# Normalising the edge rows of layers one and three on ScalarE, in 16 instructions per unit

### Which function is being tuned?

```python
h = jnp.maximum(_layernorm(x, axis=-1), 0.0)        # input of layer one, and with the new x of layer three
# layers one and two
Qh, Kh, Vh = h @ wq, h @ wk, h @ wv                  # per node, 4 heads
Eh = edge_attr @ we                                  # per edge
score = exp(clip(sum(Kh[src] * Qh[dst] * Eh) / sqrt(DH), -5, 5))
h_attn = segment_sum(Vh[src] * score, dst) / (segment_sum(score, dst) + 1e-6)
h1 = layer_norm(h + (h_attn @ wo + bo), g1, be1)
h = layer_norm(h1 + relu(h1 @ w1 + b1) @ w2 + b2, g2, be2)
# layer three
scores = clip(sum(qk[dst] * qk[src]) / sqrt(64), -5, 5)
attn = softmax of scores over the edges of one dst
h = layer_norm(segment_sum(attn * v[src], dst) @ o_w.T + o_b + x)
```

### Which lines change?

GpSimd's `norm_x` is removed, with its helper `hold`, and so is the call of VectorE's `norm_x` in the edge stages. ScalarE gets a `norm_x` of its own: 16 activations (ReLU, scale from a column of `st0`) of 128x64, one for each group of 64 features, placed in its list behind `square0`. ReLU of the scaled value stands where VectorE took the maximum first and GpSimd left it out.

```diff
@@ gpsimd
-            def norm_x(ph, u):
-                g, h = 2 * GP, u.slot
-                hold(*x_rstd_ready.done(ph, u))
-                hold(*ends_in_psum.before(ph, u))
-                pool.tensor_tensor(out=N0[:, h, :, :], in0=XM[:, h, :, :],
-                                   in1=st0[:, h, 3, :].unsqueeze(2).to_broadcast([128, g, D]), op=ALU.mult
-                                   ).then_inc(x_normed.sem, 1)
             def edges(ph):
                 def body(at):
-                    if ph in RAW:
-                        for u in at(2):
-                            if u.n >= FIRST:
-                                norm_x(ph, u)
                     for u in at(-3):
                         scatter(ph, u)
@@ scalar, edges
+                def norm_x(u):
+                    h = u.slot
+                    w(act, x_rstd_ready.done(ph, u))
+                    w(act, rows_turned.done(*dense_of(ph)))
+                    w(act, ends_in_psum.before(ph, u))
+                    for g in range(2 * GP):
+                        ins = act.activation(N0[:, h, g, :], XM[:, h, g, :], ACT.Relu, scale=st0[:, h, 3, g:g + 1])
+                    ins.then_inc(x_normed.sem, 1)
...
                     if ph in RAW:
                         for u in at(3):
                             square0(ph, u)
+                        for u in at(2):
+                            norm_x(u)
                     if ph in FFN:
                         for u in at(-2):
                             turned_out(ph, u)
@@ vector, edges
-                    if ph in RAW:
-                        for u in at(2):
-                            if u.n < FIRST:
-                                norm_x(ph, u)
```

More of the change, by code:

```diff
@@ L35 @@
 EPS, ZEPS = 1e-5, 1e-6
-FIRST = 3
 LN_EXP_SET = 6
@@ L322, in build @@
         w_loaded, m_loaded, ones_set, prep = sem("w_loaded"), sem("m_loaded"), sem("ones_set"), sem("prep")
-        pool_set, passed = sem("pool_set"), sem("passed")
+        pool_set = sem("pool_set")
         w_turned, w_taken = sem("w_turned"), sem("w_taken")
@@ L610, in run @@
                         put(ph[1], u)
-                        if nxt in RAW and i + 2 < FIRST + 2:
+                        if nxt in RAW and i < 3:
                             load_x(nxt, Unit(i + 2))
@@ L647, in _ @@
             pool.drain().then_inc(prep, 1)
-            def hold(sem_, value):
-                pool.wait_ge(sem_, value)
-                pool.sem_inc(passed, 1)
             def gather(l):
@@ L1072, in norm_x @@
                 w(dve, x_rstd_ready.done(ph, u))
[L1074 to L1077, removed]
+                if ph in DENSE:
                     w(dve, rows_turned.before(ph, half(u, 1), 4) if ph in PAIRED else rows_turned.before(ph, u))
```

### What did one profiled run look like?

The page is one execution under the profiler, slowest core; times in us unless marked ns, Lnnn a source line. Parts: engine busy times, 40 slices in busy tenths (PEclk is TensorE's granted clock), DMA queues, the critical chain, the costliest instruction groups (busy, mean ns, idle before and its releaser), DMA issues.

```text
span 2899.3 us, 33802 instructions
## 1 busy us (share of the span) xinstructions
PE 2320.3 (80%) x10305; PEld 1044.2 (36%) x10305; DVE 2309.2 (80%) x3282; ACT 1972.3 (68%) x3798; POOL 1953.5 (67%) x1864
## 2 busy tenths in 40 slices
PE   1999999957888849999999698885677777367763
PEld 1333333324444413333333344442233333234441
DVE  4887888848999718888888478884899999588983
ACT  1998999955666628888888366663688888345552
POOL 5777777703777767777776046566777777768886
PEclk9999999988999969999999799997899999688776
DMA  5444444421222015556565232230677777322210
GB/s 62 129 145 145 147 142 148 133 96 60 69 70 67 28 62 174 188 193 197 188 199 187 93 98 90 89 93 29 184 233 233 231 236 228 109 92 72 72 61 30
DMA packets 190189, 369.76 MB, mean 128 GB/s; under 512 B 60334, under 2 KB 66742, under 8 KB 189942
## 3 DMA queue, kind: packets, MB, share of 16 engines
q1 hardware_dynamic: 123714, 310.65, 31.8%
q0 software_dynamic: 58016, 56.92, 9.2%
q10 hardware_dynamic: 8280, 0.03, 0.2%
HBM read 234.34 MB, written 135.80 MB: 128 GB/s over the span
## 4 chain that ended last, share of the span: by engine, by line
PE 49%; POOL 18%; DVE 14%; issue 11%; ACT 3%; DMA 3%; ACTq 1%; POOLq 1%; DVEq 0%; SPq 0%
POOL GB L661 13%; PE banks L1424 9%; PE banks L1416 8%; PE banks L1435 7%; PE banks L1431 6%; POOL out_dram L670 4%; PE banks L1443 4%; PE banks L1388 3%; PE banks L1378 3%; DVE S L1266 3%; PE banks L1405 2%; DVE NT L1098 2%; PE banks L1407 2%; PE banks L1356 1%; PE banks L1547 1%
## 5 line engine op out<-in xcount | busy, mean ns | idle before, releaser
L661 POOL DMA_INDIRECT GB<-in_x_dram,gidx x400 | 424.3, 1061 | 139.1 <-issue 139.1
L661 POOL DMA_INDIRECT GB<-normed,gidx x400 | 394.7, 987 | 130.9 <-issue 121.7
L661 POOL DMA_INDIRECT GB<-x,gidx x400 | 383.3, 958 | 130.8 <-issue 121.3
L1416 PE MATMUL banks<-SQ,mean 128*128 128x512 f32 x738 | 430.9, 667 | 5.0 <-ACT SQ L748 3.3
L753 ACT ACTIVATE LG<-banks,vec 128x512 f32<-128x512 f32 x369 | 251.9, 683 | 175.2 <-PE banks L1416 169.5
L670 POOL DMA_INDIRECT x<-OUT,sidx x200 | 208.6, 1043 | 234.5 <-DVE OUT L1141 168.8
L760 ACT ACTIVATE HID<-banks,vec 128x512 f32<-128x512 f32 x492 | 309.6, 681 | 52.6 <-PE banks L1424 45.8
L1098 DVE SCALAR_TENSOR_TENSOR NT<-banks,vec,R 128x512 f32<-128x512 f32 x369 | 274.5, 744 | 70.0 <-ACT R L755 69.8
L1424 PE MATMUL banks<-NT,w 64*128 64x512 f32 x984 | 282.3, 649 | 45.2 <-DVE N L1124 38.5
L748 ACT ACTIVATE SQ<-banks,vec 128x512 f32<-128x512 f32 x369 | 241.1, 685 | 72.3 <-PE banks L1407 39.6
L1443 PE MATMUL banks<-ident,ZT 128*128 128x128 f32 x1476 | 249.5, 294 | 42.6 <-ACT ZT L775 37.4
(11 more groups left out here) (150 smaller groups left out, 4704.1 us busy)
## 6 DMA issues: line engine op xcount, KB each, us to landing
X<-x SPq DMA_DIRECT2D x194, 256.0 KB
X<-in_x_dram SPq DMA_DIRECT2D x96, 512.0 KB
ends<-GB SPq DMA_DIRECT2D x75, 512.0 KB, 4.6
X<-ends SPq DMA_DIRECT2D x50, 512.0 KB
out_dram<-OUT SPq DMA_DIRECT2D x97, 256.0 KB
normed<-N SPq DMA_DIRECT2D x48, 512.0 KB
N<-normed SPq DMA_DIRECT2D x48, 512.0 KB
x<-OUT SPq DMA_DIRECT2D x48, 512.0 KB
```

The lines of the kernel that those rows point to most:

```text
L661: pool.indirect_dma_start(out=GB[:, slot, g, :], out_offset=None, in_=table[l][:, :], in_offset=bass.IndirectOffsetOnAxis(ap=gidx[:, u, g: ...
L1416: pe.matmul(in_variance(ph, u), mean[:, :], SQ1[:, u.slot, :], start=True, stop=True).then_inc(variance_ready.sem, 1)
```

### What were the times without the change?

| | us |
|---|---|
| time, median of 3 runs | 2896.74 (2891.95 to 2897.27) |
| the profiled execution's own time | 2901.14 |
| its span | 2899.3 |
| busy: PE, DVE, ACT, POOL | 2320.3, 2309.2, 1972.3, 1953.5 |

### What happened to the run time?

Slower: a run takes 1.2% more time than it did.

| | before | after |
|---|---|---|
| median | 2897.01 us (4 runs, 2891.95 to 2900.91) | 2934.20 us (4 runs, 2931.25 to 2937.82) |
| ratio, 95% interval | | 1.0125 [1.0108, 1.0142] |
| profiled execution, span | 2901.14, 2899.3 us | 2931.25, 2929.5 us |
| busy PE, DVE, ACT, POOL | 2320.3, 2309.2, 1972.3, 1953.5 | 2348.9, 2252.7, 2153.3, 1842.3 |

The change costs 1.25%. The spans of the two profiled executions are 30.2 us apart, the medians 37.2.

What follows compares the result with a forecast made beforehand. The prediction took VectorE, fed by ScalarE with almost no slack, to pace layer one, and GpSimd's scatters and issue time to fill layer three's chain: 2896.7 + 57 - 21 = 2933 us, 2905 to 2980 in 8 of 10 cases.

Steps and rivals of the forecast that it cites:

- Layer three: Layer three's edge stage: without the multiplication VectorE's list sets the pace, about 12.7 us; -1.0 us over 22 units, -21 us.
- Slack in layer one: Layer one's edge stage: ScalarE feeds VectorE's sum of output squares with 0.13 us to spare; 2.6 us later per unit, +57 us.
- Length of the block: ScalarE's 16 new activations in layer one: 0.21 to 0.23 us each, about 3.6 us together.
- TensorE's clock: Layer one's thinner stage: a lower granted clock would add time as well; no size given.
- the 1.28 us of the scan: VectorE's scan, without GpSimd's multiplication beside it: 1.28 us back, swallowed in layer one by the wait for ScalarE.
- The way to the other side: Activations overlap at 0.1 us each; layer one loses 0.6 us per unit, layer three gains 1.0: 2888 us; faster 0.09.
- The time given for 0.30 us each: ScalarE's new activations in layer one: if each took 0.30 us, the kernel would take about 2975 us.

### Why the prediction came out right in its total, with two terms off

**Main cause.** The kernel is 1.25% slower because ScalarE, which works through a fixed list, now has a block of 16 activations of 128x64 ahead of the instructions that VectorE waits for in layer one. The block takes 3.92 us per unit. With one activation of 1.07 us in its place, which leaves the scaling out, and all else of the change kept, a unit of layer one took 14.8 us instead of 18.2, and the kernel 2857 us where the kernel before the change took 2902 on the same chip. Layer three gives back 32 us of the 64 that layer one loses: there ScalarE's list has room for the block, and without GpSimd's multiplication VectorE's scan takes 1.24 us in place of 2.57.

**Slack in layer one: right, with one wait that it doesn't name.** The prediction said that ScalarE fed VectorE's sum of the output squares with 0.13 us to spare, so that what is put ahead delays the unit. VectorE waits there 2.72 us after the change, and with blocks of 1.07, 2.44 and 3.92 us the stretch that holds them took 7.28, 8.54 and 10.06 us. But a block of 1.07 us cost nothing: the stretch was 7.49 us before. ScalarE had stood idle for 1.06 us ahead of its variance (L753), waiting for a matmul that TensorE starts only behind VectorE's scan. With GpSimd's multiplication gone the scan is 1.28 us shorter, and in the run with the short block that idle time is gone too. So a unit pays for the block less about what the shorter scan gives back. The prediction's sum has this in it, since it added up ScalarE's instructions without a wait between them (3.6 us of block made the sum only 2.6 us late); 0.13 us was the slack ahead of VectorE's sum, not all of the slack in ScalarE's list. No run had the short scan without any block, so this split is read from the traces and not measured apart.

**Length of the block: near, by two small errors.** It was put at 3.6 us (0.21 to 0.23 us per instruction) and is 3.92, 0.245 each; the four instructions behind it were put at 2.6 us and take 2.41, since three of them start before the one ahead has ended. The two errors nearly cancel, which is luck: the stretch grew by 2.57 us against 2.6 forecast. With eight activations of 128x128 the block took 2.44 us: (3.92 - 2.44)/8 = 0.185 us is what one more instruction costs at the same columns, and 0.06 us what its 64 columns do. The Trainium skill, "ScalarE: Activation LUTs", section "What ACT_TABLE_LOAD costs", gives 186 ns and 0.833 ns per element, 93 ns more for a pointer operand and 93 ns of overlap between neighbours; by it an estimate for 16 with a pointer as scale is 3.9 us. The trace agrees.

**TensorE's clock: named, but left out of the sum.** The other stretch of the unit, at whose end VectorE waits for TensorE, went from 7.54 to 8.16 us, with the granted clock of the stage at 0.88 instead of 1.00. That is 0.62 of the 3.19 us that a unit lost. Inside the changed kernel this stretch follows the clock from unit to unit, in a cycle of three with the same work: 7.6 us at 0.89 to 0.90, 9.0 us at 0.76, 7.8 us at 0.84. The term was put at nothing and is worth 12 us. That layer one came out only 7 us above the forecast is luck: 20 intervals between units lost the full amount and not 22, so it is 20 x 2.57 = 51 us for the block and 20 x 0.62 = 12 us for the clock, against 22 x 2.6 = 57. Filling TensorE's 2.46 us wait with extra matmuls brought the clock only to 0.90 and the kernel's ratio to 1.0115 [1.0098, 1.0131] from 1.0125, so the cause of the drop isn't that wait alone, and is open.

**Layer three: right sign, mis-sized.** The prediction took 12.7 us per unit, VectorE's list with its waits, for the pace once GpSimd was relieved, and -21 us in all. The term that failed is that pace: it is 12.31 us, and the stage gained 32 us. VectorE's list is the pace, as forecast: from 2680 to 2840 us it is busy for 145.1 us and waits for 12.2, and GpSimd, which had waited for other engines for 0.4 us there, now waits 21.3 us for VectorE's output. Only the size was off: VectorE's busy time per unit fell by about the 1.28 us of the scan, from 12.43 to 11.17 us, and its waits did not grow (1.16 and 0.92 us), where the prediction took 1.0 us off the unit. That ScalarE holds the block there for nothing was right: with one activation instead of 16 a unit of layer three took 12.26 us. With ScalarE's block in layer three alone the kernel was 1.2% faster than before (ratio 0.9883 [0.9867, 0.9900]).

**Why GpSimd's multiplication cost what it did.** The prediction booked its 1.9 us to GpSimd and the 1.28 us of the scan to VectorE as two things. They hang together. In the changed kernel with GpSimd kept busy for 1.84 us at the same place by a memset, which reads nothing, the scan stayed at 1.24 us and layer three at 12.33 us per unit, against 13.8 with the multiplication. The multiplication held the scan, and the scan held the scatter behind it (1.76 us instead of 0.97). The Trainium skill, "SBUF — State Buffer", section "Who interferes with whom", says that a VectorE instruction with two SBUF inputs contends with a GpSimd instruction that reads SBUF and not with one that only writes it. The trace agrees on both sides: 2.57 us beside the multiplication, 1.24 us beside the memset.

**The way to the other side**, a gain, needed activations that cost 0.1 us each. They cost 0.245. The time given for 0.30 us each (about 2975 us) does not follow from the prediction's own terms: 16 x 0.30 = 4.8 us in place of 3.6 is 1.2 us more for 22 units, so about 2960 us.

**The sum.** +57 - 21 = +36 us was forecast; the stages gave +64 - 32, and with the rest of the kernel +30 us between the two profiled executions and +37 us between the medians. That the total of 2933 us meets the 2934.2 measured is luck in part: layer one was 7 us too small, layer three's gain 11 us too small.

### What carries over to other kernels?

Before work is moved to an engine that looks two-thirds busy, look in each stage for the first instruction behind the new place that another engine waits for, and at how little it is early: here 0.13 us, in a stage where ScalarE was busy for 65% of the time. Sixteen small activations cost 16 fixed parts, so count instructions before columns. Weigh the same move stage by stage: ScalarE in layer three alone was a gain of 1.2%, in both layers a loss of 1.25%, and the share of a stage's chain that an instruction holds is no promise of what its removal brings: the block held 14.5% of the chain in layer three, 1.8 us per unit, and making it 2.9 us shorter brought 0.05.

### What did the runs show of the hardware that was not expected?

- GpSimd's indirect scatters last longer beside some VectorE instructions. In layer one after the change a scatter that starts beside the scan takes 1.86 us and ends 0.78 us after it (1.73 us on average over 17 units); one beside the centring, which reads two SBUF tiles, takes 1.23 us and ends 0.85 us after it; one beside a reduction, with one input, takes 0.97 us, as beside an idle VectorE. From the timeline:

```profile
828.66 1.22 DVE L1051 SCALAR_TENSOR_TENSOR XM<-st,X 128x1024 f32<-128x1024 f32 x1
829.50 1.23 POOL L664 DMA_INDIRECT normed<-N,sidx  x1 [0.30 <-issue]
...
832.31 1.86 POOL L664 DMA_INDIRECT normed<-N,sidx  x1 [0.30 <-issue]
...
834.37 1.22 DVE L1058 TENSOR_REDUCE st<-SQ 128x16 f32<-128x1024 f32 x1 [0.97 <-ACT SQ L717]
834.48 0.97 POOL L664 DMA_INDIRECT normed<-N,sidx  x1 [0.30 <-issue]
```

- The granted clock fell in a stage that was only stretched, with the same work per unit: 1.00 at 14.8 and 15.0 us per unit, 0.92 at 16.2, 0.88 at 18.2, and 0.90 at 18.0 with 20 us more of TensorE work in 220 us. What sets it is open.
